# A tower of embedding, attention and experts: the maxima turned on VectorE, and the sweep's lead cut from 24 to 20 key tiles

### Which function is being tuned?

```python
h = tok_table[x] + position_rows                # x: (2, 2048), 192 channels
q, k, v = split(layernorm(h) @ w_qkv)           # 12 heads of 16
score = einsum('binh,bjnh->bijn', q, k) * scale
weight = softmax(score, axis=2)                 # over the 2048 keys j
h = h + einsum('bijn,bjnh->binh', weight, k) @ w_out   # keys stand in for values
h = h + mixture_of_8_experts(layernorm(h)) + spectral_features(layernorm(h))
```

### What was edited?

- `whole_rows` writes the maxima into 16 of 32 columns and turns them with VectorE's transpose of 32x32 blocks; the trip of the maxima to DRAM and back by SyncE (`turn_max`) is gone.
- GpSimd cuts the turned blocks (128 partitions x 32), stores the three pieces to DRAM, waits for it, and sends each piece from there into its row of `q_pieces`.
- SyncE waits, before it issues a load of queries or keys, for the previous load of that kind, and no longer for the load just issued; in each step the sums come first, then the loads.
- `LEAD` is 4 and no longer 8: the sweep is 20 key tiles ahead, not 24. The maxima of the next step are whole after tile 11 of a step, not tile 7.
- The rows of ones and zeros are filled by two broadcast transfers at the start, and no longer by two large fills on GpSimd behind the gathers.

```diff
-                hold(sp, g.rows_set, 2)
+                hold(sp, g.rows_set, 32)
...
+                sp.wait_ge(fills_made, 2)
+                for dst, src in ((g.k6, row_ones), (g.q6, row_zeros)):
+                    wide = dst[MAX_ROW:UP].rearrange("r a h n -> r (a h n)").rearrange("r (x n) -> r x n", n=CW)
+                    sp.dma_start(wide, src[:].unsqueeze(1).to_broadcast([UP - MAX_ROW, wide.shape[1], CW])
+                                 ).then_inc(g.rows_set, 16)
...
-                pool.memset(g.k6[32:UP], 1.0).then_inc(g.rows_set, 1)
-                pool.wait_ge(g.rows_set, 1)
-                pool.memset(g.q6[32:UP], 0.0).then_inc(g.rows_set, 1)
...
-    LEAD = KT // 2
+    LEAD = 4
...
         def load_k(sp, gg):
+            sp.wait_ge(k_in, gg * 16 * LOADS)
             start_k(sp, g, gg)
-            sp.wait_ge(k_in, (gg + 1) * 16 * LOADS)
...
         def load_q(sp, i):
+            sp.wait_ge(q_in, i * 16 * LOADS)
             start_q(sp, g, i)
-            sp.wait_ge(q_in, (i + 1) * 16 * LOADS)
...
-            sp.dma_start(g.max_rows[:].rearrange("k p -> p k"), neg_max[:], allow_slow_non_contiguous=True).then_inc(max_out, 16)
-            sp.wait_ge(max_out, 16 * (i + 1))
...
-            sp.dma_start(neg_rows_f[:], g.max_rows[:]).then_inc(max_in, 16)
...
-                turn_max(sp, 0)
-                for i in range(STEPS):
-                    if i > 0:
-                        if i + 3 < STEPS:
-                            sp.wait_ge(scored, i * TURN)
-                            load_q(sp, i + 3)
-                        if i % QC == 0 and i // QC + 1 < NG:
-                            load_k(sp, i // QC + 1)
-                        invert_sums(sp, i - 1)
-                    if i + 1 < STEPS:
-                        turn_max(sp, i + 1)
+                for i in range(1, STEPS):
+                    invert_sums(sp, i - 1)
+                    if i + 3 < STEPS:
+                        load_q(sp, i + 3)
+                    if i % QC == 0 and i // QC + 1 < NG:
+                        load_k(sp, i // QC + 1)
...
                     pool.wait_ge(cut, 4 * i + 4)
+                    if i > 0:
+                        pool.wait_ge(m_in, 16 * MR * i)
+                    pool.dma_start(g.max_parts[:], neg_parts[:]).then_inc(max_out, 16)
+                    pool.wait_ge(max_out, 16 * (i + 1))
                     for part in range(MR):
                         pool.dma_start(q6[MAX_ROW + part:MAX_ROW + part + 1, ds(i % 4, 1), :, :].rearrange("r a h n -> r (a h n)"),
-                                       neg_parts[:, part, :]).then_inc(m_in, 16)
+                                       g.max_parts[:].rearrange("(b k) r j -> r k b j", k=32)[part, 0:KT]).then_inc(m_in, 16)
...
-                        if kt == 12:
+                        if kt == KT - LEAD:
                             cut_max(i + 1)
...
-                        if kt < LEAD:
+                        if kt < KT - LEAD:
                             if i + 1 < STEPS:
                                 sweep(i + 1, kt + LEAD)
...
-                    nc.vector.tensor_reduce(neg_max[:], part_max[:].rearrange("p h t c -> p (h t) c"), AX.X,
-                                            ALU.max, negate=True).then_inc(max_ready, 1)
+                    nc.vector.tensor_reduce(neg_max[:, 0:KT], part_max[:].rearrange("p h t c -> p (h t) c"), AX.X,
+                                            ALU.max, negate=True).then_inc(max_made, 1)
+                    dve.wait_ge(max_made, i + 2)
+                    if i > 0:
+                        dve.wait_ge(cut, 4 * i)
+                    nc.vector.transpose(neg_turned[:], neg_max[:]).then_inc(max_ready, 1)
```

More of the change, by code:

```diff
@@ L128, in embed_and_project @@
         rem = sb("qk_rem", [P, 3, CW])
+        row_ones, row_zeros = sb("row_ones", [UP - MAX_ROW, CW], BF16), sb("row_zeros", [UP - MAX_ROW, CW], BF16)
         ps_ta, ps_tb = ps("ps_ta", [P, CW]), ps("ps_tb", [CB, CW])
@@ L138, in embed_and_project @@
         const_made = sem("a_const_made")
+        fills_made = sem("a_fills_made")
         pe_pos = sem("a_pe_pos")
@@ L207, in _ @@
                                    pattern=[[-32, HG], [0, 32]], channel_multiplier=1).then_inc(const_made, 1)
+                pool.memset(row_ones[:], 1.0).then_inc(fills_made, 1)
+                pool.memset(row_zeros[:], 0.0).then_inc(fills_made, 1)
                 pool.wait_ge(ids_in, 16)
@@ L218, in _ @@
                         ).then_inc(gathered[i % 2], 16)
-                pool.wait_ge(const_made, 4)
-                pool.memset(g.k6[32:UP], 1.0).then_inc(g.rows_set, 1)
-                pool.wait_ge(g.rows_set, 1)
-                pool.memset(g.q6[32:UP], 0.0).then_inc(g.rows_set, 1)
             @block.tensor
@@ L420, in attention @@
         part_max = sb("part_max", [P, HG, CT, S // CW])
[L421 to L424, removed]
+        neg_max, neg_turned = sb("neg_max", [P, 32]), sb("neg_max_turned", [P, 32])
+        neg_rest = sb("neg_rest", [P, 32])
+        neg_parts = sb("neg_max_parts", [P, MR, 32], BF16)
         mixed = sb("mixed", [P, CW])
@@ L439, in attention @@
         swept, reduced = sem("b_swept"), sem("b_reduced")
-        max_ready, max_out, max_in = sem("b_max_ready"), sem("b_max_out"), sem("b_max_in")
+        max_made, max_ready, max_out = sem("b_max_made"), sem("b_max_ready"), sem("b_max_out")
         cut = sem("b_cut")
@@ L466, in load_k @@
         def load_k(sp, gg):
+            sp.wait_ge(k_in, gg * 16 * LOADS)
             start_k(sp, g, gg)
-            sp.wait_ge(k_in, (gg + 1) * 16 * LOADS)
         def load_q(sp, i):
+            sp.wait_ge(q_in, i * 16 * LOADS)
             start_q(sp, g, i)
-            sp.wait_ge(q_in, (i + 1) * 16 * LOADS)
-        def turn_max(sp, i):
-            sp.wait_ge(max_ready, i + 1)
-            sp.dma_start(g.max_rows[:].rearrange("k p -> p k"), neg_max[:], allow_slow_non_contiguous=True).then_inc(max_out, 16)
-            sp.wait_ge(max_out, 16 * (i + 1))
-            if i > 0:
-                sp.wait_ge(cut, 4 * i)
-            sp.dma_start(neg_rows_f[:], g.max_rows[:]).then_inc(max_in, 16)
         def invert_sums(sp, i):
@@ L500, in _ @@
             def _(sp):
-                sp.wait_ge(k_in, 16 * LOADS)
-                sp.wait_ge(q_in, 16 * LOADS)
                 load_q(sp, 1)
@@ L542, in cut_max @@
                 def cut_max(i):
-                    pool.wait_ge(max_in, 16 * (i + 1))
+                    pool.wait_ge(max_ready, i + 1)
                     if i > 0:
-                        pool.wait_ge(m_in, 16 * MR * i)
-                    pool.tensor_copy(neg_parts[:, 0, :], neg_rows_f[:]).then_inc(cut, 1)
+                        pool.wait_ge(max_out, 16 * i)
+                    pool.tensor_copy(neg_parts[:, 0, :], neg_turned[:]).then_inc(cut, 1)
                     pool.wait_ge(cut, 4 * i + 1)
-                    pool.tensor_tensor(neg_rest[:], neg_rows_f[:], neg_parts[:, 0, :], ALU.subtract).then_inc(cut, 1)
+                    pool.tensor_tensor(neg_rest[:], neg_turned[:], neg_parts[:, 0, :], ALU.subtract).then_inc(cut, 1)
                     pool.wait_ge(cut, 4 * i + 2)
@@ L571, in _ @@
                     copy_v(0, kt)
-                pool.wait_ge(g.rows_set, 2)
+                pool.wait_ge(g.rows_set, 32)
                 pool.wait_ge(ones_made, 2)
@@ L636, in turn @@
                         elif i + 2 < STEPS:
-                            if kt == LEAD:
+                            if kt == KT - LEAD:
                                 pe.wait_ge(q_in, (i + 3) * 16 * LOADS)
                                 pe.wait_ge(k_in, ((i + 2) // QC + 1) * 16 * LOADS)
-                            sweep(i + 2, kt - LEAD)
+                            sweep(i + 2, kt - (KT - LEAD))
                         for h in range(2, HG):
@@ L688, in row_tile @@
                     if kt == 0 and i > 0:
-                        dve.wait_ge(max_ready, i)
+                        dve.wait_ge(max_made, i + 1)
                     h0, t, quarters = sweep_part(kt)
@@ L698, in whole_rows @@
                     if i > 0:
-                        dve.wait_ge(max_out, 16 * i)
-                    nc.vector.tensor_reduce(neg_max[:], part_max[:].rearrange("p h t c -> p (h t) c"), AX.X,
-                                            ALU.max, negate=True).then_inc(max_ready, 1)
+                        dve.wait_ge(max_ready, i)
+                    nc.vector.tensor_reduce(neg_max[:, 0:KT], part_max[:].rearrange("p h t c -> p (h t) c"), AX.X,
[4 more added lines that the diff above has]
+                    nc.vector.transpose(neg_turned[:], neg_max[:]).then_inc(max_ready, 1)
                 def invert(i):
@@ L707, in invert @@
                     nc.vector.reciprocal(inv[:], sums[:]).then_inc(inv_ready, 1)
+                nc.vector.memset(neg_max[:], 0.0).then_inc(max_made, 1)
                 for kt in range(KT):
@@ L715, in _ @@
                     for kt in range(KT):
```

(8 more changed lines are left out.)

### What does the profiler show before the change?

The page is one execution under the profiler, slowest core; times in us unless marked ns, Lnnn a source line. Parts: engine busy times, 40 slices in busy tenths (PEclk is TensorE's granted clock), DMA queues, the critical chain, the costliest instruction groups (busy, mean ns, idle before and its releaser), DMA issues. The chain is left out here.

```text
span 1802.8 us, 40136 instructions
## 1 busy us (share of the span) xinstructions
PE 1566.6 (87%) x14310; PEld 794.8 (44%) x14311; DVE 1287.9 (71%) x2120; ACT 1112.0 (62%) x2031; POOL 395.8 (22%) x629
## 2 busy tenths in 40 slices
PE   6796499988997999799979999997946989999992
PEld 2242033322332233233323333324935989999992
DVE  4667799978996899699969999932566465544552
ACT  2142088877886788688868888895237434444440
POOL 7401000110011011100110011010001555555561
PEclk9996599998999999899989999999958999999996
DMA  4064300030013000300030000001340212222224
GB/s 136 32 149 103 90 11 14 17 46 14 15 17 46 15 17 14 49 14 15 14 49 14 14 14 15 6 8 41 128 130 18 36 31 37 39 39 37 37 37 151
DMA packets 129963, 77.10 MB, mean 43 GB/s; under 512 B 72257, under 2 KB 121073, under 8 KB 129825
## 3 DMA queue, kind: packets, MB, share of 16 engines
q1 hardware_dynamic: 112354, 57.77, 14.0%
q0 software_dynamic: 17472, 17.42, 5.7%
HBM read 48.20 MB, written 26.44 MB: 41 GB/s over the span
## 5 line engine op out<-in xcount | busy, mean ns | idle before, releaser
L693 DVE TENSOR_REDUCE part_max<-ps_sweep 128x2 f32<-128x1024 f32 x768 | 901.2, 1219 | 82.6 <-PE ps_sweep L612 75.5
L679 ACT ACTIVATE probs<-ps_score 128x512 f32<-128x512 f32 x1482 | 797.0, 601 | 247.3 <-PE ps_score L600 241.5
L600 PE MATMUL ps_score<-q_pieces,k_pieces 112*32 112x512 bf16 x5928 | 459.7, 385 | 18.9 <-DMA q_pieces<-neg_max_parts 13.1
L624 PE MATMUL ps_out<-probs,v_group 128*32 128x512 f32 x3072 | 401.3, 598 | 2.8 <-ACT probs L679 1.8
L612 PE MATMUL ps_sweep<-k_pieces,q_pieces 48*128 48x512 bf16 x1536 | 284.2, 403 | 83.2 <-DVE part_max L693 66.9
L600 PEld LDWEIGHTS ps_score<-q_pieces,k_pieces 112*32 112x32 bf16 x5928 | 134.2, 95 | 352.6 <-ACT probs L679 224.3
L612 PEld LDWEIGHTS ps_sweep<-k_pieces,q_pieces 48*128 48x128 bf16 x1536 | 73.5, 93 | 336.7 <-DVE part_max L693 164.2
L1374 ACT ACTIVATE mixed_all<-ps_h 128x768 f32 (+1 forms) x71 | 57.6, 811 | 209.3 <-PE ps_h L1283 209.3
L1282 PE MATMUL ps_h<-e_x_t_a,mixed_all 128*128 128x128 f32 x852 | 167.3, 278 | 2.5 <-DVE e_x_t_b L1395 1.8
L1283 PE MATMUL ps_h<-e_x_t_b,mixed_all 65*128 65x128 f32 x852 | 166.2, 276 | 0.0
L1291 PE MATMUL ps_y<-w_all,mixed_all 128*128 x852 | 155.0, 332 | 12.0 <-issue 10.1
(11 more groups left out here) (258 smaller groups left out, 1291.2 us busy)
## 6 DMA issues: line engine op xcount, KB each, us to landing
qk_parts<-qk_parts_sb SPq DMA_DIRECT2D x24, 384.0 KB, 3.0
k_pieces<-qk_parts SPq DMA_DIRECT2D x72, 128.0 KB, 6.1
q_pieces<-qk_parts SPq DMA_DIRECT2D x288, 32.0 KB, 1.9
w_all<-in_w_dram SPq DMA_DIRECT2D x8, 576.0 KB, 8.2
expert_sums<-zero_rows SPq DMA_DIRECT2D x1, 3072.0 KB, 11.2
x_rows<-x SPq DMA_DIRECT2D x8, 384.0 KB, 2.6
w_a<-in_w_dram SPq DMA_DIRECT2D x8, 384.0 KB
f_sums<-expert_sums SPq DMA_DIRECT2D x8, 384.0 KB, 6.6
```

The source lines that it names most:

```text
L600: ins = nc.tensor.matmul(banks[score_bank(u)][c:c + 32, :], k6[0:KR, (i // QC) % 2, h, kt * P + c:kt * P + c + 32], q6[0:KR, i % 4, h, :], ...
L624: ins = nc.tensor.matmul(ps_out[32 * h:32 * (h + 1), :], vcur[:, kt, h, :], probs[:, kt % 2, h, :], start=(kt == 0), stop=(kt == KT - 1))
L679: nc.scalar.activation(probs[:, kt % 2, h, :], banks[score_bank(u)], ACT.Exp, scale=SCALE).then_inc(exped, 1)
L693: nc.vector.tensor_reduce(part_max[:, h0:h0 + 2, t, c], ps_sweep[n][:], AX.X, ALU.max).then_inc(reduced, 1)
```

### What were the times without the change?

| what | us |
|---|---|
| median of 3 runs (1795.16 to 1835.89) | 1830.81 |
| profiled execution, its own time | 1804.59 |
| its span | 1802.8 |
| TensorE busy | 1566.6 (87%) |
| VectorE busy | 1287.9 (71%) |
| ScalarE busy | 1112.0 (62%) |
| TensorE in 240 to 400 us | 155.45 of 160 |
| VectorE in 240 to 400 us | 146.95 of 160 |

### What was predicted before the run?

It took the attention as bound by VectorE's maxima and TensorE nearly in lockstep, about 2.5 us per key tile. Gains of 68 us minus 25 of new waits, about 43, led from 1830.81 to 1785 us, between 1742 and 1818.

### Faster or slower?

The edit saved 4.2% of the run time.

The changed kernel takes 1729.69 us (median of 4 runs, 1711.28 to 1745.31), the kernel before 1815.85 us over its four runs. The ratio is 0.9576, with a 95% interval of 0.9473 to 0.968; it leaves out the slow runs (1830.81 and 1835.89 us before, 1745.31 us after), so it stands for some 76 us, where the medians of all runs differ by 86. The profiled executions took 1727.16 us after and 1804.59 us before, 77.4 us apart, so the pair of traces carries the account.

What follows compares the result with a forecast made beforehand.

Steps and rivals of the forecast that it cites:

- The chain is as forecast: In key-load steps: the load issued at 391.08 held the sums until 405.03, and TensorE stood for 10.83 us.
- The term for the key loads: Attention steps that load keys: SyncE no longer waits for a load before serving the sums; four loads, 43 us gained.
- the list of idle times: Three idle times of TensorE in the attention expected to go: its start, four key loads, four sweep tiles; 68 us gained.
- the first maxima: Attention's start: maxima ready at 191.04 us, scores beginning near 203 instead of 220.54; 17 us gained.
- the lead: Sweep: four key tiles move from the stretch without scores into the stretch with scores alone; 8 us gained.
- the shorter chain: Attention's start: about 10 us for transpose, cut, store and row transfers of the maxima, without the slow DRAM transfer; 17 us gained.
- The 2 us per tile behind the 8: Sweep: each overlap of a moved key tile with scores saves about 2 us, 8 us in all.
- The new waits: Attention steps: TensorE waits for maxima, 15 us in five value-copy steps, perhaps 10 in ordinary steps and key loads; 25 lost.
- The forecast's way to a slower kernel: Maxima's chain takes 13 us, not 9; all 23 later steps wait, some 100 us, ending near 1865; slower had chance 0.08.

### Why was the prediction right in direction and short by half?

The forecast was a gain of 43 us, to about 1785 us from a median of 1830.81. Measured were 1729.69 us, 86 us less than the 1815.85 us of the kernel before; the two profiled executions are 77 us apart. Of the 55 us between the time forecast and the time measured, 26 come from the starting point: the median of 1830.81 lies that far above the 1804.59 us of the profiled execution in which the gains were read. The rest is gain that the forecast left out or made too small.

**The main cause of the gain is SyncE's order in the four steps that load keys.** With a lead of 24 tiles, and everything else as changed, the old order (loads first, each waited for, then the sums) took 1759.94 us and the new one 1709.22: 50.7 us, with the four steps at 52.7 to 54.0 us instead of 40.2. With the lead of 20 tiles, as in the change itself, the old order took 1752.41 us, and its four steps are together 41.7 us over the undisturbed length in the trace, against 6.5 with the new one: 35.2 us. The chain is as forecast: the sums wait behind the key load, VectorE waits 11 to 12 us at its reciprocal of the sums, the sweep's buffers aren't emptied meanwhile, TensorE stops. How much of it is the order and how much the wait for each load to land was not measured apart.

**The term for the key loads was mis-sized: 43 us forecast, 53.5 us in the trace.** The forecast multiplied TensorE's wait in one such step, 10.83 us, by four. But the steps of the kernel before that load keys take 54.0, 54.3, 53.0 and 52.6 us instead of 40.1, which is 53.5 us over. What a wait of TensorE doesn't show is the restart. Busy time of TensorE, its granted clock (behind the count), share of the transfers and GB/s around that stop, in the kernel before:

```profile
392.00:398.00 6.00, 5.92 (x70) 1.00 1.06 152
398.00:410.00 12.00, 1.22 (x16) 0.67 0.47 58
410.00:416.00 6.00, 5.44 (x36) 0.53 0.06 22
416.00:422.00 6.00, 5.83 (x70) 1.00 0.15 1
```

After 12 us with 1.22 us of work the granted clock stands near its lower level of 1.2 GHz (0.53 of 2.4) for some 6 us, and 36 products run where 70 do otherwise: about 3 us more per stop, which is what the step is longer by than its wait. The page "TensorE: Matmul & The Clock Gate" of the Trainium skill (Part 1, the HAM clock gate) says that the half clock is TensorE's default state and that activity releases it; this trace agrees (0.53 after the stop, 1.00 from 416 us on), though with the long memsets put back into the changed kernel the clock stayed at 0.50 through some 45 us of unbroken work in the first stage. The length of a step, not the wait in it, is the price.

**The step that failed outright is the list of idle times: it began at the attention and left out the first stage.** The forecast's three gains were the first maxima, the key loads and the lead. It put the move of two long GpSimd memsets to two transfers at nothing, without a reason. In the two traces the sweep starts 20.9 us earlier after the change, and part of that is this move. In the kernel before, four `TENSOR_SCALAR` operations of VectorE took 21.62 us beside those memsets (45.70 to 66.42 us), against 1.41 us in the changed kernel, and everything behind them in the first stage's second chunk of rows stood. The kernel before with the fills alone moved was 15.3 us shorter by the medians (1791.61 against 1806.88; ratio 0.9912, 0.987 to 0.9954), and its sweep started 31.4 us earlier in the trace. With the fills put back as two long memsets, the changed kernel took 1743.89 us and its sweep started at 151.8 us; with the same fill in 24 short memsets the sweep started at 122.0. Only some 10 of those 30 us are VectorE's: after a stop of 8.61 us TensorE worked at a granted clock of 0.50 from 66 to about 111 us. The row could have been read beforehand: four operations that take 21.62 us beside a memset take 1.25 us in the next chunk of the same trace. The page "Advanced Engine Details and Errata" of the Trainium skill (VectorE Performance Modes, Mode Summary) says that VectorE's second port to SBUF is shared with GpSimd, and that GpSimd's instructions and VectorE's two-port ones block each other. The runs agree: the `TENSOR_SCALAR` operations, with source and target in SBUF, were held for the rest of the memset (one begun at 53.61 us took 4.50 us instead of 0.17 and ended 0.03 us after the memset).

**The start of the attention was nearly right.** Forecast were 17 us for the shorter chain and 8 us for the lead, 25 together; from the sweep's start to the first score it is 46.1 us instead of 66.4, which is 20.3. With a lead of 24 tiles it is 53.9, so the chain gave 12.5 us and the four tiles 7.8. The chain itself took 9.2 us where about 10 was allowed. The 2 us per tile behind the 8 were given without a row; they came out.

**The new waits were right in place and size.** Forecast were 25 us, 15 of them in steps that copy values. In the changed kernel the steps exceed 40.2 us by 20.9 us together, 14.5 of them in the five steps with a value copy's late cut and the rest in the key-load steps beside them; the others hide the chain. But the lead was booked as a gain of 8 us with these waits as a price beside it, and not netted: with 24 tiles of lead and the rest as changed the kernel took 1709.22 us, 20.5 us less by the medians, with ratios whose intervals overlap. The shorter lead is the part of this change that costs time in the traces: it gives 7.8 us ahead of the first score and takes 22.8 in the steps, 15.0 net.

**The sum, from the traces:** 20.9 us ahead of the sweep, 20.3 to the first score, and in the steps 53.5 for the key loads and 7.8 for smaller waits of the kernel before, less 20.9 for the new waits and 2.8 left over (the first step is 1.0 us longer than before, and each undisturbed one some 0.05 us): 78.8, of which the stages behind the attention take 1.6. Against the 43 us forecast, the first stage makes the largest difference, 20.9, then the key loads, 10.5, and the smaller waits, 7.8. The forecast's way to a slower kernel, a chain of 13 us that every later step waits for, did not come: undisturbed steps stayed at 40.2 us.

**What stays open.** Part of the runs' spread comes from the first stage. In every trace TensorE's first pairs of products of 512 columns take 2.07 us, and later ones 1.12, from the same program text; what differs is when the products become short: at 36 to 38 us in five traces, among them that with 24 tiles of lead, at 59 us in the changed kernel, at 79 in that with 24 tiles and the old order, and at 91 in the kernel before. With the long memsets put back the pairs grew to 2.07 us again, and there the granted clock read 0.50. In the long stretches at the start of the others it reads 1.00 with products of the same length, so that those ran at the lower clock too is likely, but not shown, and what sets their end is open. For the same reason the price of the fills is known only as 8 to 24 us by the timed runs. By the traces it is 9 to 31: the sweep starts at 151.8 and 154.1 us with the long memsets, and in the five traces with transfers at 122.7, 122.8, 122.9, 133.2 and 142.6.

### What carries over to other kernels?

Here a queue that waited for a long load to land held up the small transfers behind it; waiting for the previous load before the next issue, with the small, needed transfer first, took the stop away. Price such a stop by the length of the disturbed step against an undisturbed one, since TensorE's restart at the lower clock came on top of the wait (13.4 us per step against 10.8 of wait). Read the timeline beside every long GpSimd instruction that a change moves, from the kernel's first stage on. When a lead is shortened, set the time that the hand-over takes in the worst step against the time that the new lead leaves.

### What was not expected of the hardware?

Two long memsets on GpSimd (13.74 and 6.92 us) held VectorE's `TENSOR_SCALAR` until the running memset ended: 21.62 us for four operations of 1.41. Cut into 24 memsets of about 1 us each (16.00 us for the 16 of the first kind, 7.95 for the 8 of the second) they cost VectorE 3.8 us in all, and GpSimd 24.0 us instead of 20.7. VectorE's sums of two tensors in SBUF were not held: 0.95 us beside a memset and 0.95 without.

With the long memsets put back into the changed kernel, TensorE stood for 8.61 us behind VectorE and then worked from 66 to about 111 us at a granted clock of 0.50, without a pause: 36 products from 80 to 100 us, where 68 ran with the short memsets. The stop thus cost more through the clock than through the wait.
